# Two attention stages of a twelve-stage kernel, rewritten as pipelines over the sequences

**Trace summary.** How to read it: one execution, slowest core, us unless ns; L and a number is a source line. 1 busy time by engine, 2 the same in 40 slices (tenths; PEclk the granted TensorE clock), 3 DMA queues, 4 the chain that set the end, 5 groups by cost and what they waited for, 6 DMA issues and landing times. The chain is left out here.

```text
span 5413.3 us, 98509 instructions
## 1 busy us (share of the span) xinstructions
PE 4338.7 (80%) x29735; PEld 2976.5 (55%) x29804; DVE 3751.8 (69%) x9297; ACT 3054.4 (56%) x6481; POOL 2419.3 (45%) x1639
## 2 busy tenths in 40 slices
PE   6777788887777699799879979979986576586777
PEld 5666555555666466366446646636644444434664
DVE  6999777777999687478558868737856334436774
ACT  6777688876777567267457756626742133123223
POOL 5999311116999477167222237616722500501110
PEclk8999999998999899899989989989997687688889
DMA  4000388880000000000000000000002402220000
GB/s 162 0 0 0 109 293 282 287 277 18 0 0 0 13 0 0 17 1 0 4 8 1 1 14 0 0 17 1 0 4 83 78 19 75 38 69 12 0 0 20
DMA packets 176222, 257.64 MB, mean 48 GB/s; under 512 B 29750, under 2 KB 99468, under 8 KB 175244
## 3 DMA queue, kind: packets, MB, share of 16 engines
q1 hardware_dynamic: 163724, 244.82, 13.8%
q0 software_dynamic: 12288, 10.49, 1.3%
HBM read 124.70 MB, written 130.55 MB: 47 GB/s over the span
## 5 line engine op out<-in xcount | busy, mean ns | idle before, releaser
L1861 POOL TENSOR_TENSOR l0b_S<-l0b_sim 128x1024 f32<-128x1024 f32 x256 | 494.3, 1969 | 136.1 <-ACT l0b_sim L1924 109.8
L1861 POOL TENSOR_TENSOR l0a_S<-l0a_sim 128x1024 f32<-128x1024 f32 x256 | 494.3, 1968 | 78.3 <-ACT l0a_sim L1924 56.4
L1896 PE MATMUL l0b_WT<-ident,l0b_w 128*128 128x128 f32 x2048 | 270.4, 289 | 66.4 <-DVE l0b_w L1994 61.6
L1896 PE MATMUL l0a_WT<-ident,l0a_w 128*128 128x128 f32 x2048 | 269.1, 288 | 63.6 <-DVE l0a_w L1994 58.7
L1994 DVE SCALAR_TENSOR_TENSOR l0a_w<-l0a_S,l0a_best,l0a_SG 128x1024 f32<-128x1024 f32 x256 | 311.2, 1276 | 8.3 <-ACT l0a_SG L1941 4.4
L1994 DVE SCALAR_TENSOR_TENSOR l0b_w<-l0b_S,l0b_best,l0b_SG 128x1024 f32<-128x1024 f32 x256 | 311.2, 1276 | 7.8 <-ACT l0b_SG L1941 4.4
L1896 PEld LDWEIGHTS l0b_WT<-ident,l0b_w 128*128 128x128 f32 x2048 | 242.0, 149 | 109.6 <-DVE l0b_w L1994 109.5
L1896 PEld LDWEIGHTS l0a_WT<-ident,l0a_w 128*128 128x128 f32 x2048 | 240.4, 148 | 107.0 <-DVE l0a_w L1994 107.0
L1941 ACT ACTIVATE l0b_SG<-l0b_S 128x1024 f32<-128x1024 f32 x256 | 260.0, 1024 | 58.0 <-DVE l0b_w L1994 53.0
L1941 ACT ACTIVATE l0a_SG<-l0a_S 128x1024 f32<-128x1024 f32 x256 | 260.0, 1024 | 55.0 <-DVE l0a_w L1994 49.8
L790 ACT ACTIVATE l0att_XS<-l0att_XP 128x768 f32<-128x768 f32 x256 | 224.9, 878 | 70.1 <-PE l0att_XP L631 66.1
(11 more groups left out here) (663 smaller groups left out, 12828.5 us busy)
## 6 DMA issues: line engine op xcount, KB each, us to landing
shifted_rows<-l0att_XS SPq DMA_DIRECT2D x256, 384.0 KB, 3.2
l0att_BD<-shifted_rows SPq DMA_DIRECT2D x256, 256.0 KB, 3.5
expert_sums<-nothing SPq DMA_DIRECT2D x32, 528.0 KB, 13.2
l2ac_back<-expert_sums SPq DMA_DIRECT2D x32, 256.0 KB, 4.2
l2bc_back<-expert_sums SPq DMA_DIRECT2D x32, 256.0 KB, 4.2
enter_raw<-L_attn_w SPq DMA_DIRECT2D x4, 512.0 KB, 6.7
l2a_wg<-L_ffn_gate_w SPq DMA_DIRECT2D x1, 2048.0 KB
l2a_wu<-L_ffn_up_w SPq DMA_DIRECT2D x1, 2048.0 KB
```

What stands on the lines that cost most here:

```text
L1861: pool.tensor_tensor(S[:, h, :].rearrange("p (a c) -> p a c", a=NK), a, c, ALU.add).then_inc(sm["summed"], 1)
L1896: o = pe.matmul(WT[:, n // 4, (n % 4) * P:(n % 4 + 1) * P], w[:, h % W_RING, n * P:(n + 1) * P], ident[:, :], start=h == 0 and n % 4 == 0, ...
```

**Old kernel.**

- three runs: 5415.63 us median, 5413.25 to 5424.47
- profiled execution: 5415.05 us, of which the span from the first to the last instruction is 5413.3
- mean granted TensorE clock, as a share of 2.4 GHz: 0.911
- TensorE, VectorE, ScalarE, GpSimd busy over the span: 80%, 69%, 56%, 45%

**Task.**

```python
def _L2_attn_ref(X, W_q, W_k, W_v, b_q, b_k, b_v):     # one head of 128
    Q, K, V = X @ W_q + b_q, X @ W_k + b_k, X @ W_v + b_v
    A = softmax(einsum('bsd,btd->bst', Q, K) / sqrt(128), axis=2)
    return einsum('bst,btv->bsv', A, V)

def _L3_attn_ref(x, latent_queries, W_k, W_v, W_g, W_p):
    # H = 16 heads of 8, L = 64 latents, chunks of cs = 128 tokens: nc = 2 a sequence
    k, v = rope(x @ W_k.T), x @ W_v.T
    gates = softmax((x @ W_g.T).reshape(B, T, H, L) * scale, axis=-1)
    scores = einsum('zhld,bhncd->bhnlc', q, kc) * scale
    causal = arange(cs)[None, :] <= arange(L)[:, None]   # only the first 64 tokens of a chunk are seen
    probs = softmax(where(causal, scores, -inf), axis=-1)
    attn = einsum('bhnlc,bhncd->bhld', probs, vc)        # summed over the chunks
    weighted = einsum('bhld,bthl->bthd', attn, gates)
    return weighted.reshape(B, T, C) @ W_p.T
```

**Patch.** Both functions are rewritten; nothing else changes but their constants and the layout of the latent queries in device memory (now eight whole 128 x 128 matrices with zeros in place, one load).

`full_attention`: the loop is written out over the 16 sequences. There is no `xs`; TensorE reads `XN`. Buffers are doubled (V is threefold), and each engine works on several sequences in one step. The scores stay in PSUM: VectorE takes their negated maximum there, ScalarE's exponential reads them there; the scale goes into the queries.

`latent_attention`: written out as well, without the 17th front part. Keys, rotation and values are made for the 64 open tokens of each chunk only. The gates are no longer divided: their exponentials are transposed as they are, the denominators of all heads are made by eight matmuls against `own` beside the numerators, each into a group of 32 partitions, inverted by ScalarE as exp(-ln), and multiplied into the result. `att` keeps 32 columns of a pair. The subtraction of the scores' maximum (`lower`) and the division of the probabilities (`divide`) go from VectorE to GpSimd. In a step, the second half of the gates of sequence b and the first half of those of b + 1 come in a row, at its head.

```diff
 def full_attention(nc, tag, R, XN, A, W, ident):
+                def project(b):
+                    x = XN[:, b * L:(b + 1) * L]
+                    if b >= 1:
+                        pe.wait_ge(sm["q_ready"], b)
+                        pe.wait_ge(sm["k_ready"], b)
+                        pe.wait_ge(sm["v_copied"], b)
...
+                project(0)                                   # TensorE
+                for b in range(NB + 2):
+                    if b < NB: score(b)
+                    if b + 1 < NB: project(b + 1)
+                    if b >= 2: value(b - 2)
+                    if 1 <= b <= NB: turn(b - 1)
...
+                queries(0); values(0)                        # ScalarE
+                for b in range(NB + 1):
+                    if b < NB: exponentials(b)
+                    if b + 1 < NB: queries(b + 1)
+                    if b >= 1: copy(b - 1)
+                    if b + 1 < NB: values(b + 1)
...
+                keys(0)                                      # VectorE
+                for b in range(NB + 2):
+                    if b < NB: largest(b)
+                    if b + 1 < NB: keys(b + 1)
+                    if b >= 2: residual(b - 2)
+                    if b < NB: divide(b)
 def latent_attention(nc, tag, X, XN, A, W, ident):
-        loads = 16 * (8 + 16)
+        loads = 16 * 9
...
+                rotated_keys(0); lower(0)                    # GpSimd
+                for b in range(NB):
+                    divide(b)
+                    if b + 1 < NB: rotated_keys(b + 1); lower(b + 1)
...
+                def gates(b, t):                             # TensorE
                     for q in range(2):
+                        if 2 * b + t >= 1:
+                            pe.wait_ge(sm["g1_made"], 2 * (2 * b + t - 1) + q + 1)
+                        pe.matmul(GA[:, q, :], XN[:, b * L + t * P:b * L + (t + 1) * P], wg[:, q * 512:(q + 1) * 512], start=True,
+                                  stop=True).then_inc(sm["g_made"], 1)
+                def attend(b):
...
+                    for i in range(NP_):
+                        c = 32 * (i // 2)
+                        o = pe.matmul(AT[:, 32 * i:32 * i + 32], prT[:, i, :], V[:, b % 2, c:c + 32], start=True, stop=True)
+                def weigh(b):
...
+                    for k in range(2):
+                        for c in range(4):
+                            i = 2 * c + k
+                            pe.matmul(ND[32 * c:32 * c + 32, 0:L], att[:, i, :], gT[:, i, :], start=k == 0, stop=k == 1,
+                                      skip_group_check=True)
+                    for k in range(2):
+                        for c in range(4):
+                            i = 2 * c + k
+                            o = pe.matmul(ND[32 * c:32 * c + 32, L:2 * L], own[:, k, :], gT[:, i, :], start=k == 0, stop=k == 1,
+                                          skip_group_check=True)
+                    o.then_inc(sm["weighted"], 1)
+                keys_and_values(0); gates(0, 0); scores(0)
+                for b in range(NB + 1):
+                    if b + 1 < NB: keys_and_values(b + 1)
+                    if b < NB: gates(b, 1)
+                    if b + 1 < NB: gates(b + 1, 0)
+                    if b >= 1: weigh(b - 1)
+                    if b < NB: turn_probs(b)
+                    if b + 1 < NB: scores(b + 1)
+                    if b >= 1: finish(b - 1)
+                    if b < NB: attend(b); turn_gates(b, 0); turn_gates(b, 1)
...
+                def invert(b):                               # ScalarE
                     act.wait_ge(sm["weighted"], b + 1)
+                    act.activation(logden[:, :], DEN, ACT.Ln).then_inc(sm["den_logged"], 1)
...
+                    act.activation(shareden[:, :], logden[:, :], ACT.Exp, scale=-1.0).then_inc(sm["den_shared"], 1)
+                copy_values(0); gate_exponentials(0, 0); score_exponentials(0)
+                for b in range(NB + 1):
+                    if b + 1 < NB: copy_values(b + 1)
+                    if b >= 1: invert(b - 1)
+                    if b < NB: gate_exponentials(b, 1); copy_probs(b); copy_gates(b, 0)
+                    if b + 1 < NB: gate_exponentials(b + 1, 0); score_exponentials(b + 1)
+                    if b < NB: copy_gates(b, 1)
...
+                rotate_keys(0); gate_tile(0, 0); mask_scores(0); add_up(0)    # VectorE
+                for b in range(NB + 1):
+                    if b + 1 < NB: rotate_keys(b + 1)
+                    if b < NB: gate_tile(b, 1)
+                    if b + 1 < NB: gate_tile(b + 1, 0)
+                    if b >= 1: divide_weighted(b - 1)
+                    if b + 1 < NB: mask_scores(b + 1)
+                    if b >= 1: residual(b - 1)
+                    if b < NB: own_channels(b)
+                    if b + 1 < NB: add_up(b + 1)
```

More of the change, by code:

```diff
@@ L124, in constants @@
     out["latent_mask"] = np.concatenate([m, m], 0).astype(f)
[L125 to L126 removed]
+    own = np.zeros((P, 2, 32), f)
+    for k in range(2):
         for s in range(2):
[L128 to L129 removed]
+            own[64 * s:64 * s + 64, k, (2 * k + s) * 8:(2 * k + s) * 8 + 8] = 1
+    out["own_channels"] = own
     part = np.zeros((P, NT, 32), f)
@@ L397, in _ @@
+                queries(0)
+                values(0)
+                for b in range(NB + 1):
+                    if b < NB:
+                        exponentials(b)
+                    if b + 1 < NB:
+                        queries(b + 1)
+                    if b >= 1:
+                        copy(b - 1)
+                    if b + 1 < NB:
+                        values(b + 1)
             @block.vector
             def _(dve):
-                dve.sem_inc(sm["trip_done"], 1)
                 dve.wait_ge(sm["loaded"], 64)
-                dve.wait_ge(sm["cleared"], 1)
@@ L423 @@
+                keys(0)
+                for b in range(NB + 2):
+                    if b < NB:
+                        largest(b)
+                    if b + 1 < NB:
+                        keys(b + 1)
+                    if b >= 2:
+                        residual(b - 2)
+                    if b < NB:
+                        divide(b)
 PART_OF_Q = (0, 0, 1, 0, 2, 1, 1, 2)
@@ new lines, in finish @@
+                def finish(b):
+                    pe.wait_ge(sm["divided"], b + 1)
+                    pe.matmul(F_, wp[:, :], wt[:, :], start=True, stop=True).then_inc(sm["final"], 1)
+                keys_and_values(0)
+                gates(0, 0)
+                scores(0)
+                for b in range(NB + 1):
+                    if b + 1 < NB:
+                        keys_and_values(b + 1)
+                    if b < NB:
+                        gates(b, 1)
+                    if b + 1 < NB:
+                        gates(b + 1, 0)
+                    if b >= 1:
+                        weigh(b - 1)
+                    if b < NB:
+                        turn_probs(b)
+                    if b + 1 < NB:
+                        scores(b + 1)
+                    if b >= 1:
+                        finish(b - 1)
+                    if b < NB:
+                        attend(b)
+                        turn_gates(b, 0)
+                        turn_gates(b, 1)
@@ new lines, in _ @@
+                rotate_keys(0)
+                gate_tile(0, 0)
+                mask_scores(0)
+                add_up(0)
+                for b in range(NB + 1):
+                    if b + 1 < NB:
+                        rotate_keys(b + 1)
+                    if b < NB:
+                        gate_tile(b, 1)
+                    if b + 1 < NB:
+                        gate_tile(b + 1, 0)
+                    if b >= 1:
+                        divide_weighted(b - 1)
+                    if b + 1 < NB:
+                        mask_scores(b + 1)
+                    if b >= 1:
+                        residual(b - 1)
+                    if b < NB:
+                        own_channels(b)
+                    if b + 1 < NB:
+                        add_up(b + 1)
```

454 lines of the change are left out of this document (250 added, 204 removed).

**Outcome.** The edit saved 3.8% of the run time.

The changed kernel takes 5208.43 us (median of 4 runs, 5197.82 to 5219.6) against 5418.09 of the kernel before on the same chip (4 runs, 5413.25 to 5424.47): ratio 0.9617, interval 0.9604 to 0.9631. The forecast was 5218. The profiled execution took 5210.67 us with a span of 5208.9; before it was 5415.05 and 5413.3.

The account below looks back on a forecast made before the run. The prediction took both stretches to be set by chains from engine to engine, not by a full engine. Savings of 77 us in l2att and 120 in l3att, 197 together, took 5415 to 5218; range 5200 to 5236.

Parts of the forecast that it names:

- the case given 0.58: Whole kernel: time as walked, 5200 to 5236 us, allowing 0.5 us a step either way in l3att.
- rival (a): l3att: TensorE's clock falls each step, +3 us a step, 5266 us, or every second step, 5242; chance 0.18.
- The other signs: Signs of being wrong: `weigh` at 6 us or more, TensorE idle of kind "issue", ScalarE table loads between Ln and Exp.
- l2att, -77: `full_attention` stretch: steps of 4.0 us, end at 4445.5 instead of 4522.9, so 77 us saved.
- The cycle named: l2att: values copied, project, value, turn, copy, next values' copy closes on itself and sets the step at 4.0 us.
- the scores' cycle: l2att: scores, maximum, exponentials and queries close on themselves at 3.6 us, shorter than the cycle through the values.
- Rival (b): l2att: TensorE stays at half clock, +48 us, 5266 us in all; chance 0.06.
- l3att, -120: `latent_attention` stretch: a chain across engines at 16.7 us a step, end 5189.5 instead of 5309.1, 120 us saved.
- rival (c): l3att: `weigh`'s matmuls do not overlap, 6.9 us instead of 1.9, +5 a step, 5298 us; chance 0.03.
- Rivals (e): Both stretches: sequencers wait for the written-out loops' code, slower than before, 5430 us at 6.7 a step; chance 0.02.
- (f): Both stretches: the chain is as before in another order, so no gain; chance 0.02.
- Rival (d): l3att: ScalarE's queue lets score exponentials go sooner, step approaches TensorE's 13.4 us, up to -53, 5165; chance 0.11.

Follow-up runs that it names:

- e9: Changed kernel with a second PSUM bank for the values in l2att, taken from the transposes; 5204.93 us, ratio 0.9619 to the kernel before.
- e4: Changed kernel with two useless matmuls in TensorE's rest ahead of the next sequence's gates in l3att; 5199.67 us, ratio 0.9598 to the kernel before.
- e12: Changed kernel with eight useless weighing-shaped matmuls in TensorE's rest, round four groups in odd steps, all in one group in even steps; 5216.04 us, one run.
- e8: Changed kernel with the subtraction of the scores' maximum moved from GpSimd back to VectorE; 5219.45 us, ratio 0.964 to the kernel before.
- e7: Changed kernel with the division of the probabilities moved from GpSimd to VectorE, behind the reciprocal; 5251.93 us, ratio 0.9698 to the kernel before.
- e3: Changed kernel with the weighing of sequence b-1 put ahead of the first gates of b+1 on TensorE; 5166.74 us, ratio 0.9547 to the kernel before.
- e5: Changed kernel with ScalarE making the score exponentials ahead of the next gate tile's exponentials; 5192.18 us, ratio 0.9587 to the kernel before.
- e10: Changed kernel with the weighing's matmuls issued group by group instead of going round the four groups; 5218.03 us, ratio 0.9638 to the kernel before.

**Why the prediction was right.**

The forecast of 5218 is 10 us above the median measured, and by the time it is the case given 0.58. By the mechanism it is that case with part of rival (a): a clock of 0.5 inside l3att's steps, which the prediction had named as a sign of being wrong, was there in 9 of 15 steps. The other signs did not come: `weigh` took 1.86 us, TensorE had no idle time of kind "issue" in the steps, and ScalarE's one table load of the stage comes ahead of its first step, at 4814.19. That the time came so near is in part luck: two errors in l3att's steps hid each other, and l2att gained 7 us more than forecast, l3att 4 less.

**l2att, -77, measured -84.0.** The cycle named (values copied, project, value, turn, copy, values) is the one that closes: the wait of 0.19 a step is there, and e9 takes it away. That its number came so near is an error in the sum and luck: the terms as listed make 4.23, not 4.0, even without the last hand-over (those of the scores' cycle make 3.5, not 3.6). Measured from one projection's start to the next, project is 1.38, value 0.87, the turn with its hand-over 0.63 (listed as 0.98), the copy 0.49 until the values' copy starts (0.6), that copy 0.38 and the last hand-over 0.15: 3.90. TensorE's rows for the lead-in, a steady step and the last scores:

```profile
4362.11 1.22 PE L358 MATMUL l2att_PJ<-XN,l2att_wq 128*128 128x256 f32 x2 [7.48 <-DMA l2att_bias<-L_attn_bias]
...
4364.86 2.04 PE L370 MATMUL l2att_SC<-l2att_kT,l2att_qT 128*128 128x256 f32 x4
4366.70 1.06 PE L358 MATMUL l2att_PJ<-XN,l2att_wq 128*128 128x256 f32 x2
...
4370.07 0.59 PE L358 MATMUL l2att_PJ<-XN,l2att_wq 128*128 128x256 f32 x2
...
4400.65 0.67 PE L358 MATMUL l2att_PJ<-XN,l2att_wq 128*128 128x256 f32 x2 [0.19 <-ACT l2att_V L416]
...
4422.84 1.03 PE L370 MATMUL l2att_SC<-l2att_kT,l2att_qT 128*128 128x256 f32 x4
```

From the first projection (4362.11) to the end of the last residual add (4430.10) it was 68.0 us instead of 73.3. The term that was mis-sized most is the lead-in: 2.75 to the first scores instead of 6.3, of which 3 were allowed for the lower clock. That clock was there (the query projection, one matmul, took 1.22 and 1.06 us before 0.59, the first scores 2.04 against 1.03), but the first three steps, from maximum to maximum, took only 3.33 to 3.47 against 3.90, as the cycle was not yet filled: the 3 us were not needed. The 15 steps took 57.98 instead of 60, the end 7.26 instead of 7. Between the norms' marks the gain holds 1.3 us more, from outside this stretch, and 77 was 77.4 before rounding. Rival (b) is out, at 0.96.

**l3att, -120, measured -116.3.** The chain is the one walked, hand-over by hand-over. With zero at the end of the reciprocal (4936.06) the gates started at 2.12 (walked 2.4), the weighing at 4.04 (4.15), probabilities at 5.90 (6.1), scores at 6.83 (7.15), attending at 9.05 (9.5), the first copy of gates at 11.49 (12.05), the sum at 14.49 (15.15). All terms but that of the gates (1.75 walked, 1.92 measured) were a little too long, most of all VectorE's way to the first subtraction, and the step came to 16.0 instead of 16.7. Rival (a) then took the same back: its price was +3 a step in every one or every second step, and it was 1.64 in 9 of 15. 6 x 16.0 and 9 x 17.64 make the mean of 16.98 against 16.7 walked: 4.2 us over 15 steps. Had each error come alone, the kernel would have been at some 5195 (e4's stage, 13.4 shorter), outside that case's 5200 to 5236, or, with the walked step and the clock's 9 x 1.64, at some 5233. What the prediction held against (a), that the rest is "now 2.7", was no argument: at 2.10 it still cost 9 steps.

**The smaller steps.** `weigh`'s 32 records took 1.86 us as summed, so rival (c) is out, and e12 shows that the overlap is the reason. The Trainium skill (TensorEngine Tiling (Array Packing), Key Properties) says that tiles work in parallel and that a change of mode drains the engine; 3.64 against 1.09 shows the first here, and of the second the trace has room for 0.1 us: the second half of the weighing lasts 0.98 until the transposes start, the first 0.88. GpSimd's subtraction was ready 0.67 us early (walked 0.8) and is hidden (e8), the division is cheaper beside VectorE than on it (e7). VectorE stood 3.07 before the sum (2.9). The loads were waited for less than before, from the norm to the first work on them 24.4 us instead of 28.3 (3.9 less, taken as 3.5); zero of step 0 came 13.6 after them (14.5), and the end 14.1 behind the last zero (14.5). Rivals (e) and (f) are out with the stages' lengths. Rival (d), ScalarE's queue letting the scores' exponentials go sooner, gave 5165 for a step at TensorE's 13.4; the change doesn't come there. That e3 took 5166.74 is not (d): its step is 13.99, by the weighing's place in TensorE's order, and l2att gained 7 us more than forecast. The order on ScalarE that (d) names is e5's, and it is worth 0.62 a step by itself.

Two things are still open: why the same rest of 2.10 us costs the clock 9 times and not the other 5, and why the expert stages, which nobody touched, drift by up to 10 us between executions.

**What to carry to other kernels.**

Walk the step in each engine's order and look where the longest engine rests inside it: work that is ready (here the weighing of the sequence before) belongs in that rest, ahead of what waits; that one exchange of two lines was worth 40 us, a third of what the whole rewriting of this stage gained. Two savings on one chain add only until another cycle is as long; after each, read which wait ends last again. A rest of TensorE has a second price, the clock, which the busy times of a walk do not show: read the granted clock behind each rest.

**What the hardware showed.**

Whether the same work ran at 2.4 or 1.2 GHz depended on the rest ahead of it. Behind rests of 0.24 us (e3), 0.39 (e4), 1.08 (e12) and 1.48 (e5) no steady step was long; behind 2.10 it was 9 of 14 (the change; 8 of 14 in e8, e9 and e10), behind 3.42 (e7) 13 of 14; and the first step's gates, behind 5.3 to 7.5 us, were slow in every run of the rewritten stage. Useless matmuls in that rest made the stage 13.4 us shorter (e4). And matmuls of 32 output columns share TensorE four at a time, in both orders of issue that were tried: 1.07 us for eight in turn, 1.09 for two after two on one group, 3.64 on a single group.
